# Tiles of z and of the second normalisation transposed by DMA instead of on TensorE

### What is the reference?

```python
z = layernorm(x)                                   # the "z" of the kernel
q, k, v = z @ Wq + bq, z @ Wk + bk, z @ Wv + bv    # 16 heads of 64
qn, kn = unit(elu(q)), unit(elu(k))
kv  = einsum('bhsd,bhse->bhde', kn, v)
ctx = einsum('bhsd,bhde->bhse', qn, kv) / 8
a   = layernorm2(ctx @ Wo + bo + z, g1, be1)       # the "attention rows"
x1  = x + layernorm2(gelu(a @ W1 + b1) @ W2 + b2 + a, g2, be2)
z2  = layernorm(x1)                                # the second normalisation
h   = bitlinear(z2, w_fc) + gate * (z2 @ v.T @ fast_b.T @ u.T)
y   = x1 + bitlinear(relu(h) ** 2, w_proj)
```

### What does the change do?

Of the 64 tiles, 31 are transposed by a DMA from SBUF to SBUF that SyncE issues: tiles 1 to 15 of z (one transfer of 128 x 2048 bf16 each) and the 16 tiles of z2 (two transfers of 128 x 1024 each). Their transposes on TensorE and the copies out of PSUM go. Tile 0 of z, q and the attention rows stay as they were. Two semaphores, by the tile's parity, count the transfers. Those who used to wait for the copies (TensorE) or for the end of the transpose (ScalarE, before it writes the next z into the same buffer, and VectorE, before it writes over the split of z2) now wait for the transfer. In the first loop, SyncE issues the first two weight slabs, then the transpose of z tile s + 2, then the load of x for tile s + 3, then a third slab; before, all slabs came ahead of the load of x. In the feed-forward the transposes are issued after ring steps 7, 15, 23 and 31 of the stage that makes z2.

```diff
+        T16 = T_t[:].bitcast(BF16).rearrange("p (m t) -> p m t", m=2 * ND)
...
+        td = [sem("td0"), sem("td1")]
...
+        def wait_tile(eng, j):
+
+            eng.wait_ge(td[j % 2], sum(16 if m < NT else 32 for m in range(2 - j % 2, j + 1, 2)))
+
+        def wait_z1(eng, g):
+
+            wait_tile(eng, NT + 4 * g + 2)
+            wait_tile(eng, NT + 4 * g + 3)
...  (SyncE)
+            def transpose_z(s):
+
+                if s >= 3:
+                    wait_tile(sy, s - 2)
+                sy.dma_start(out=T16[:, :, s * 128:(s + 1) * 128], in_=ZHL, transpose=True
+                             ).then_inc(td[s % 2], 16)
...
+            sy.wait_ge(z_lo, 2)
+            transpose_z(1)
+            load_x(2)
             sy.wait_ge(pw_split, 2 * ND)
             load_slab(0)
             load_slab(1)
-            sy.wait_ge(z_lo, 2)
-            load_x(2)
 
             for s in range(NT):
-                slabs_of(s)
+                slabs = [n for n, sl in enumerate(SLABS) if sl[2] == s]
+                for n in slabs[:2]:
+                    next_slab(n)
+                if s + 2 < NT:
+                    sy.wait_ge(z_lo, s + 3)
+                    transpose_z(s + 2)
                 if s + 3 < NT:
-                    sy.wait_ge(z_lo, s + 3)
                     load_x(s + 3)
+                for n in slabs[2:]:
+                    next_slab(n)
...
+                    if k in LN_STAGE and i % 8 == 7:
+                        lt = 4 * LN_STAGE[k] + i // 8
+                        j = NT + lt
+                        wait_tile(sy, j - 2)
+                        sy.wait_ge(l_zl, lt + 1)
+                        for l, z in enumerate((ZH[lt % 4], ZL[lt % 4])):
+                            sy.dma_start(out=T4[:, l, :, lt * 128:(lt + 1) * 128], in_=z,
+                                         transpose=True).then_inc(td[j % 2], 16)
...  (TensorE)
             for s in range(NT):
-                t.wait_ge(te_hi, s + 1)
-                t.wait_ge(te_lo, s + 1)
+                if s:
+                    wait_tile(t, s)
+                else:
+                    t.wait_ge(te_hi, 1)
+                    t.wait_ge(te_lo, 1)
...
-                if s + 1 < NT:
-                    t.wait_ge(z_hi, s + 2)
-                    t.wait_ge(z_lo, s + 2)
-                    transposes(s + 1, both(ZHL))
...
-                    if k in ZT_STAGE:
-                        zg = ZT_STAGE[k]
-                        for tt in range(4):
-                            if i == zt_slot(kind, tt):
-                                if tt == 0:
-                                    t.wait_ge(tmp_ok, MAIN0[k])
-                                t.wait_ge(l_zl, 4 * zg + tt + 1)
-                                transposes(3 * NT + 4 * zg + tt, (ZH[tt], ZL[tt]),
-                                           other + 2, other + 3)
                     if k in T2_STAGE and i == t2_slot(kind):
                         zg = T2_STAGE[k]
                         t.wait_ge(half_ev, HALF0[k - 1] + 1)
+                        wait_z1(t, zg)
...  (ScalarE, z_affine)
-                if s:
-                    a.wait_ge(tr_lo, s)
+                if s == 1:
+                    a.wait_ge(tr_lo, 1)
+                elif s:
+                    wait_tile(a, s - 1)
                 a.copy(ZHL[:, 0:1024], XS).then_inc(z_hi, 1)
...  (VectorE, w2_half)
+                if g:
+
+                    wait_tile(v, NT + 4 * (g - 1) + t)
```

More of the change, by code:

```diff
@@ L73 @@
 LN_STAGE = {stage_of("W2", g, 1) + 1: g for g in range(G)}
-ZT_STAGE = {k + 1: g for k, g in LN_STAGE.items()}
 T2_STAGE = {k + 2: g for k, g in LN_STAGE.items()}
 YEV_STAGE = {stage_of("PJ", g, 1) + 1: g for g in range(G)}
-def zt_slot(kind, t):
-    return 2 * t + 2 if kind == "W2" else t + 1
 def t2_slot(kind):
@@ L320, in store_slab, with next_slab @@
                                      ).then_inc(wo_out[o % 2], 16)
+            def next_slab(n):
+                store_slab(n)
+                if n + 2 <= N_LOOP1:
+                    load_slab(n + 2)
+                elif N_LOOP1 <= n < len(SLABS) - 1:
+                    load_slab(n + 1)
             def slabs_of(tile):
@@ L482, in prog_sync @@
                             sy.wait_ge(p_ev, 2 * NT)
-                            sy.wait_ge(tr_lo, 3 * NT)
+                            sy.wait_ge(tr_lo, 2 * NT + 1)
                             load_pj(0)
@@ L618, in prog_pe @@
                     t.wait_ge(q_lo, s - 1)
-                    transposes(NT + s - 2, both(QHL[s % 2]))
+                    transposes(1 + s - 2, both(QHL[s % 2]))
                 if 4 <= s < 4 + ND:
@@ L622, in prog_pe @@
                     if p == 0:
-                        t.wait_ge(kvt_ok, 1)
+                        t.wait_ge(kvt_ok, 2)
                         t.wait_ge(wof_in, 16 * ND)
@@ L633, in prog_pe @@
             for s in range(NT):
-                t.wait_ge(te_hi, NT + s + 1)
-                t.wait_ge(te_lo, NT + s + 1)
+                t.wait_ge(te_hi, s + 2)
+                t.wait_ge(te_lo, s + 2)
                 for j in range(2):
@@ L647, in prog_pe @@
                     t.wait_ge(a_lo, s - 1)
-                transposes(2 * NT + s - 2, both(QHL[s % 2]))
+                transposes(NT + 1 + s - 2, both(QHL[s % 2]))
             for k, (kind, g, h, ns) in enumerate(STAGES):
@@ L672, in prog_pe @@
                         if i == 0:
-                            j_last = 2 * NT + 4 * g + 4 if kind == "W1" else 3 * NT + 4 * g + 4
-                            t.wait_ge(te_hi, j_last)
-                            t.wait_ge(te_lo, j_last)
+                            if kind == "W1":
+                                t.wait_ge(te_hi, NT + 1 + 4 * g + 4)
+                                t.wait_ge(te_lo, NT + 1 + 4 * g + 4)
+                            else:
+                                wait_z1(t, g)
                         t.wait_ge(ring_in[n % NR], 16 * (n // NR + 1))
@@ L708, in prog_pe @@
                                             t.wait_ge(pj_ot, 16)
[L709 to L712, removed]
                                         if tt == 3 and k == 5:
@@ L716, in prog_pe @@
                                         if tt == 0:
-                                            t.wait_ge(te_hi, 3 * NT)
-                                            t.wait_ge(te_lo, 3 * NT)
+                                            t.wait_ge(te_hi, 2 * NT + 1)
+                                            t.wait_ge(te_lo, 2 * NT + 1)
                                         if tt == 2:
@@ L742, in prog_pe @@
                         t.wait_ge(a_lo, s + 1)
-                        transposes(2 * NT + s, both(QHL[s % 2]))
+                        transposes(NT + 1 + s, both(QHL[s % 2]))
                     if k == 0:
@@ L883, in prog_act @@
                     slab_hi(n)
-                if s + 1 < NT:
-                    t_lo(s + 1, s + 1)
                 if s + 2 < NT:
@@ L907, in prog_act @@
                 if s >= 2:
-                    t_lo(NT + s - 2, s - 2)
+                    t_lo(1 + s - 2, s - 2)
                 a.wait_ge(kq_u, NT + s + 1)
@@ L921, in prog_act @@
                 a.wait_ge(kq_n, 2 * (NT + s + 1))
-                if s < 2:
-                    a.wait_ge(tr_lo, NT)
+                if s == 0:
+                    wait_tile(a, NT - 1)
+                elif s == 1:
                     a.wait_ge(v_ev, 2 * NT)
                 else:
-                    a.wait_ge(tr_lo, NT + s - 1)
+                    a.wait_ge(tr_lo, 1 + s - 1)
                 a.copy(QHL[s % 2][:, 0:1024], QN).then_inc(q_hi, 1)
@@ L933, in prog_act @@
                 slabs_of(2 * NT + s)
-                j = 2 * NT + s - 2
-                t_lo(j, j % NT)
+                t_lo(NT + 1 + s - 2, (s - 2) % NT)
                 a.wait_ge(a_ok, s + 1)
-                a.wait_ge(tr_lo, 2 * NT + s - 1)
+                a.wait_ge(tr_lo, NT + s)
                 a.copy(QHL[s % 2][:, 0:1024], PO[s % 2]).then_inc(a_hi, 1)
@@ L993, in prog_act @@
                         if i in (2, 4):
-                            j = 3 * NT - 2 + i // 2 - 1
-                            t_lo(j, j % NT)
+                            s = NT - 2 + i // 2 - 1
+                            t_lo(NT + 1 + s, s)
                         if i == NF - 1:
@@ L1012, in prog_act @@
                         a.copy(ZH[i // 8], ZT).then_inc(l_zh, 1)
[L1013 to L1017, removed]
         def prog_dve(v):
@@ L1116, in prog_dve @@
                     slab_lo(n)
-                if s + 1 < NT:
-                    t_hi(s + 1, s + 1)
                 if s + 2 < NT:
@@ L1165, in prog_dve @@
                 if s >= 2:
-                    t_hi(NT + s - 2, s - 2)
+                    t_hi(1 + s - 2, s - 2)
                 elu_ss(NT + s)
@@ L1221, in prog_dve @@
                 slabs_of(2 * NT + s)
-                j = 2 * NT + s - 2
-                t_hi(j, j % NT)
+                t_hi(NT + 1 + s - 2, (s - 2) % NT)
```

(4 more changed lines are left out.)

### Where does the old version spend its time?

How to read it: one execution, slowest core, us unless ns; L and a number is a source line. 1 busy time by engine, 2 the same in 40 slices (tenths; PEclk the granted TensorE clock), 3 DMA queues, 4 the chain that set the end, 5 groups by cost and what they waited for, 6 DMA issues and landing times.

```text
span 3204.3 us, 41283 instructions; the slowest of 8 cores (3162.7 to 3204.3 us)
## 1 busy us (share of the span) xinstructions
PE 3114.0 (97%) x15378; PEld 1464.7 (46%) x15378; DVE 1228.8 (38%) x1861; ACT 719.6 (22%) x1027; POOL 291.0 (9%) x308
## 2 busy tenths in 40 slices
PE   6999989889999999999999999999999999999998
PEld 3555544444444444444444444444444444444443
DVE  5555456677666444431162122006312201631311
ACT  4333236532255211110032011003201100320310
POOL 0111123221100000100010000001000000100000
PEclk8999999998899999999999999999999999999999
DMA  5433355666666796433242333334233333332322
GB/s 186 145 132 113 112 161 156 180 166 158 193 223 237 217 242 192 134 120 119 89 127 95 109 122 105 104 108 131 92 103 128 105 100 116 122 97 84 110 91 82
DMA packets 187892, 433.05 MB, mean 135 GB/s; under 512 B 59296, under 2 KB 75808, under 8 KB 187696
## 3 DMA queue, kind: packets, MB, share of 16 engines
q1 hardware_dynamic: 172608, 379.91, 38.4%
q0 software_dynamic: 14592, 50.34, 5.0%
q10 hardware_dynamic: 496, 0.15, 0.0%
HBM read 353.78 MB, written 76.55 MB: 134 GB/s over the span
## 4 chain that ended last, share of the span: by engine, by line
PE 85%; DVE 5%; DMA 3%; ACT 2%; POOL 2%; issue 2%; SPq 0%; DVEq 0%; ACTq 0%; POOLq 0%
PE ps L681 20%; PE ps L688 14%; PE ps L538 13%; PE ps L730 7%; PE ps L731 7%; PE ps L732 7%; PE ps L735 6%; PE ps L736 6%; POOL col L1417 2%; PE ps L547 1%; DMA R<-w 1%; PE ps L691 1%; DVE R L1055 1%; DMA R<-wpj 1%; DVE col L1068 1%
## 5 line engine op out<-in xcount | busy, mean ns | idle before, releaser
L681 PE MATMUL ps<-T,R 128*128 128x512 bf16 x3072 | 679.6, 383 | 1.2 <-ACT R L967 1.2
L538 PE MATMUL ps<-H,T 128*128 128x512 bf16 x2208 | 507.5, 393 | 2.1 <-DVE T L1025 2.1
L681 PEld LDWEIGHTS ps<-T,R 128*128 128x128 bf16 x3072 | 301.4, 99 | 361.3 <-issue 23.3
L688 PE MATMUL ps<-T,R 128*128 128x512 bf16 x2048 | 462.9, 379 | 0.0
L730 PE MATMUL ps<-R,H 128*128 128x512 bf16 x1024 | 388.1, 379 | 1.3 <-ACT R L967 0.7
L731 PE MATMUL ps<-R,H 128*128 128x512 bf16 x1024 | 388.1, 379 | 0.0
L732 PE MATMUL ps<-R,H 128*128 128x512 bf16 x1024 | 388.1, 379 | 0.0
L735 PE MATMUL ps<-R,H 128*128 128x512 bf16 x960 | 363.9, 379 | 0.0
L736 PE MATMUL ps<-R,H 128*128 128x512 bf16 x960 | 363.8, 379 | 0.0
L538 PEld LDWEIGHTS ps<-H,T 128*128 128x128 bf16 x2208 | 221.0, 101 | 274.4 <-issue 71.2
L1396 DVE CAST H<-R 128x512 bf16<-128x512 f32 x256 | 109.3, 427 | 534.8 <-ACT R L981 350.0
(11 more groups left out here) (140 smaller groups left out, 2391.5 us busy)
## 6 DMA issues: line engine op xcount, KB each, us to landing
R<-w1s SPq DMA_DIRECT2D x128, 512.0 KB, 3.5
R<-w2s SPq DMA_DIRECT2D x128, 512.0 KB, 3.3
R<-fcs SPq DMA_DIRECT2D x128, 288.0 KB, 2.8
R<-pjs SPq DMA_DIRECT2D x64, 512.0 KB, 3.3
R<-x SPq DMA_DIRECT2D x32, 512.0 KB, 5.5
R<-w1t SPq DMA_DIRECT2D x32, 512.0 KB, 5.6
w1s<-R SPq DMA_DIRECT2D x32, 512.0 KB, 5.2
R<-w SPq DMA_DIRECT2D x32, 512.0 KB, 5.8
```

The source lines that it names most:

```text
L538: ins = t.matmul(bank(b), T4[:, l, k, ts], wslab(w, k)[:, cols], start=(pi == 0 and k == 0), stop=(pi == 2 and k == ND - 1))
L681: ins = t.matmul(bank(b), slot[:, o:o + 128], T4[:, l, c, gcols], start=(pi == 0 and c == 0), stop=(pi == 2 and c == ND - 1))
L688: t.matmul(bank(b), slot[:, c * 128:(c + 1) * 128], T4[:, l, c, gcols], start=(l == 0 and c == 0), stop=False)
```

### What were the times without the change?

| | |
|---|---|
| time, median of 3 | 3197.99 us (3197.83 to 3198.83) |
| the profiled execution's own time | 3205.8 us |
| its span, slowest core | 3204.3 us |
| busy: TensorE, its weight loads, VectorE, ScalarE, GpSimd | 97%, 46%, 38%, 22%, 9% |
| TensorE's share of the chain that ended last | 85% |
| mean DMA rate | 135 GB/s |

### What happened to the run time?

The edit saved 0.7% of the run time.

The changed kernel takes 0.993 of the time before, 95% interval 0.9904 to 0.9957: about 22 us of 3198 (14 to 31 us), with medians over all executions of 3177.5 against 3199.34 us. Executions in which a die ran over 1% longer than the other at a lower clock, or whose time was over 1.5% above the fastest, are left out of the ratio, but smaller falls of the clock, as in the stretch of q and the attention rows, are left in and move a whole time by as much as this change does (3177 to 3202 us among the executions of the kernel before that count, 3154 to 3190 us after).

A forecast was written before the change was run, and what follows sets the result against it. TensorE was taken to set the end where the change acts: 31 tiles at 0.89 us give 27.6 us, less one or two for collisions, so 3172 us, between 3163 and 3222; faster by over 0.2% with 0.66.

The forecast's parts named there:

- The feed-forward: Second normalisation in the feed-forward stages: sixteen tiles off TensorE, 0.89 us each, taken as an estimate from the V and K loop.
- The loop: Loop over V and K: fifteen z tiles off TensorE, whose sixteen transposes fill 0.89 us per tile without a gap.
- The copies out of PSUM: Per tile about 1.0 us on ScalarE and 0.7 us on VectorE disappear, on engines with idle time, and give nothing.
- room for several times the price of a plain load: Transposing transfers of 512 KB per tile cause no new TensorE wait; a plain 512 KB load lands in 5.5 us.
- the 27 us of the forecast: V and K loop: a tile's split is ready about 27 us before its projection, with 23.6 us per turn.
- The feared mechanism: SyncE's queue: transposes hold ring loads 20 us, TensorE starves some 8 us at twelve to sixteen tiles; about 3290 us; slower 0.25.
- The sum: All 31 tiles taken off TensorE at 0.89 us each: 27.6 us, all on the path that ends last.
- collisions: One or two microseconds taken off the gain, while no new wait of TensorE for the tiles themselves was expected.

### Why was the prediction right?

The forecast was 3172 us, 26 us under the time before, and faster; measured were about 22 us less (0.993 of the time before, interval 0.9904 to 0.9957).

The main cause is TensorE's own time. It is the engine that ends last, with hardly an idle gap in the stretches concerned, and each tile that it no longer transposes gives back the 0.89 us that sixteen transposes took there. This is shown by a kernel that kept the transfers and only gave TensorE sixteen useless transposes per tile again. Its loop over V and K went from 344.6 back to 355.7 us (356.7 before the change). In the feed-forward, the second pair of W2 stages went from 169.4 back to 173.0 us and the rest up to the last PJ (the second product of the ternary feed-forward) from 1475.7 to 1486.5 us, both exactly as before the change. Its whole time was 1.0038 of the kernel before.

- The feed-forward: sixteen tiles at 0.89 us were forecast, 14.2 us by an estimate carried over from the loop. Measured: 3.6 + 10.8 = 14.4 us. With these tiles alone moved, the stretches were the same as with the whole change.
- The loop, of which each turn takes one row tile: fourteen turns at 0.89 us make 12.5 us. Measured: 12.1 us. On the slowest core waits of 0.2 to 0.5 us came up in four turns, in front of the kv product (the matmuls of the normalised k with v): the chain on VectorE, ScalarE and GpSimd that normalises k had ended just before TensorE came to it, and TensorE now comes 0.89 us earlier.
- The copies out of PSUM on VectorE and ScalarE were said to give nothing. That held in the loop and the feed-forward: without them, but with TensorE's time put back, the loop was 1.0 us shorter than before and the feed-forward not at all. At the start it did not quite hold. There VectorE's chain ends last, and from the landing of the first slab of W1 weights to the first kv product it takes 20.7 us without the copies, against 21.3 us before.
- The transfers were given room for several times the price of a plain load. No row priced a transposing transfer, so that they fit was in part luck. It held: a transposing transfer landed after 4.1 us (median), and on the slowest core TensorE waited for one once, 0.5 us. The room in the loop was smaller than the 27 us of the forecast, but ample: in the changed kernel the split of a tile ended at 342.87 us and its projection, the second half of the matmuls that start at 355.01 us, began some 23 us later. With twenty of the 31 tiles' transfers issued twice the DMA share of the loop rose from 0.50 to 0.64 and the loop from 344.6 to 344.9 us. The feared mechanism, ring loads held up by 20 us behind a tile's transposes, did not come: two issues for a tile of z2 (the second normalisation) take 2 x 1.3 us on SyncE's queue.
- What was mis-sized is the fifteenth tile of z, number 1. The sum counted it with 0.89 us won, and left one or two microseconds off for collisions. In fact the start, until the first kv product, became 1.6 us longer (72.9 to 74.5 us, where two kernels with the same start differ by up to 1.3 us). On one core TensorE came 8.8 us earlier to the zeroing of the banks for the kv product, and waited 15.32 us instead of 3.95 us behind it.
- The start is set by the load of the first W1 slab (a piece of the W1 weights that ScalarE and VectorE split there), whose split stands ahead of the evictions of k in VectorE's program: from its landing to the first kv product it was 20.7 us on each of the eight cores. Over the eight cores this load was issued at a median of 47.6 us, before at 48.3 us, but landed 6.4 us after its issue instead of 3.4 us. In the queue the transpose of tile 1 and a load of x now stood ahead of it, and landed first. With the slabs ahead of the transpose, and also let go two weight splits earlier, the first kv product came 3.7 us earlier on the core with the 15.32 us (median of eight: 2.3 us). But there the slab was issued 4.0 us earlier and landed as long after its issue as in the changed kernel (8.2 and 7.9 us), so the earlier issue made the difference; what the order alone costs isn't shown.

The stretches add up to 24.9 us: 14.4 + 12.1 - 1.6. That the whole times give 22 us with an interval of 14 to 31 us is no contradiction, and most of the difference isn't attributed: the stretch of q, which the change hardly touches, differs by some 30 us between cores through its clock. On core 5, whose span fell by 22.1 us, 3.0 us were lost again after the start of the last PJ (122.1 to 125.1 us), where TensorE was granted 0.50 of full speed for 6.7 us behind a wait of 3.5 us. Over the eight cores that last stretch has the same median before and after, 123.6 us.

### What carries over to other kernels?

Work taken off the engine that ends last is worth the time from its start to the start of what follows, read from a timeline in a gapless stretch; the busy time of the group would have overstated it (the sixteen spare transposes show 1.06 us busy, and the next matmul started 0.89 us after them). Look then at the chain that ends next behind it: it may end 0.3 us later (the normalised k in the loop) or hold a whole prologue (the first slab), and the gain ends there. And price a transfer that goes into a queue where loads land in turn by what stands behind it as well as by its own duration: the W1 slab issued behind one, and behind a load of x, landed after 6.4 instead of 3.4 us.

### What did the runs show of the hardware that was not expected?

- A transposing transfer from SBUF to SBUF loads the 16 DMA engines for much of its time to landing (4.4 us for 512 KB). In the loop the DMA share rose from 0.36 of 355.69 us (kernel before, core 1) to 0.50 of 343.98 us for thirteen tiles, so (172.0 - 128.1) / 13 = 3.4 us of all sixteen engines per 512 KB; the second copies cost (0.64 x 344.40 - 172.0) / 11 = 4.4 us each. That is 120 to 155 GB/s, an estimate from shares that other traffic is part of. The Trainium skill gives 261 GB/s as the effective rate of one kernel's DMA transposes with a non-contiguous middle dimension, and about 350 to 400 GB/s for the contiguous case (DMA: Bandwidth & Descriptors, "Latency and other measured facts"). This case's share gives about half of the lower figure; the measurement decides here. The lines are those of the two windows above and this one of the kernel before:

```profile
74.81:430.50 355.69, 355.29 (x1905) 181.76 (x1905) 186.11 (x251) 113.87 (x107) 58.26 (x56) 1.00 0.36 122
```

- On SyncE's queue such an issue takes 1.3 us (256 KB) or 2.0 us (512 KB), and 5.4 to 8.4 us when it is issued among the first weight loads; the x load behind it took 0.6 us.
- The granted clock differs between cores of one execution in the same stretch: from 700 to 870 us of the kernel before, core 1 had 0.84 of full speed and core 5 had 0.96, with TensorE busy for 160.0 and 158.2 us but 766 and 907 matmuls done. From the 16th kv product to the first W1 the two cores took 433.8 and 402.5 us for the same work at a mean granted clock of 0.91 and 0.97, a difference larger than the change.
